# Edge mask of a graph attention layer written by indirect scatters of single values into two matrices in memory

## The chip, the cores and the metric

One core of one Trainium2 chip (trn2) runs the whole program. The metric is the device time of one execution in microseconds (us). TensorE is PE in the profile (PEld its weight loads), VectorE is DVE, ScalarE is ACT, GpSimd is POOL, SyncE is SP; a q behind an engine's name is its sequencer.

## The reference

The part that matters here is the edge mask of the attention. There are 384 nodes and 6144 edges with a source, a destination and a type.

```python
w = jax.nn.softplus(edge_type_weights)                 # 4 weights
mask = jnp.full((N, N), -jnp.inf)                      # N = 384
mask = mask.at[src, dst].set(w[edge_type - 1])         # 6144 edges, the last one wins
diag = jnp.diagonal(mask)
mask = mask.at[idx, idx].set(jnp.where(jnp.isneginf(diag), w[3], diag))
q, k, v = x @ wq.T + bq, x @ wk.T + bk, x @ wv.T + bv
q2, k2, v2 = (a second projection of each, split into 16 heads of 64)
attn = softmax(q2 @ k2.T / 8 + mask)                   # the mask is the same for all heads
out = (attn @ v2) @ wo.T + bo
```

Layer norms stand before this layer and before the one behind it, a mixture of four experts (two of them per token), which the change doesn't touch.

## The kernel before, in words

The work is one list of instructions for each engine; semaphores set the order between engines.

All weight matrices are 1024 wide and are read in blocks of 128 rows, 512 KB each in fp32. One block is one *unit*. SP loads the block into a slot of `raw` (L431). ACT and DVE split it into a high and a low fp16 half in `xn` (L1159, L1458, the helper `w_part`, called two units ahead as `w_ahead`). SP turns both halves with one DMA transpose into `w` (L425), which it issues as soon as DVE's half is written. PE then makes the product of the unit: 24 matmuls of 128x384 at L705 (`product`). ACT and DVE bring it back from the accumulator (L1190, L1516, L1522) as the high and low halves of q, k or v.

- *Outer projections*: 24 units (0 to 23), in four rounds of six. The first round is written out, the others are hardware loops.
- *Inner projections*: `inner_phase(r, ...)` for r = 0 to 7, three units each (24 to 47). Phase 0 has only the projections; from phase 1 on, the attention of the phase before is worked into the products (`att_step`): two matmuls make a score (L810, L812), DVE adds `negmask` to it (L1623), ACT takes the exponential. The second score operands are laid out by four small DMAs of POOL per phase (`stack_q`, `stack_k`, L619 to L629).

The mask is made beside this, in four steps.

1. Each edge has the key 384 * src + dst. The edges are in 48 batches of 128. POOL copies the keys of a batch along rows of `keyb` (L586), PE turns them (`key_turns`, L717), DVE compares each edge's key with the later ones of its batch (`compare_keys`, L1531, four batches a group, 12 groups) and gets `later`, the number of later edges with the same key in the same batch. All of this lies in the first round (`keys_per_unit`).
2. In rounds 1 to 3, DVE makes two one-hot matrices per batch (`oh_src`, L1565 and L1578; `oh_dst`, L1566 and L1579), the second scaled with a power of two that holds batch number and type, zero for an edge with a later twin. PE adds their product into three accumulator banks: three matmuls of 128x384 per batch (`add_batch`, L730), 16 batches a round, between the units' products. Six more matmuls bring in the diagonal (L722).
3. In phase 0, DVE reads the three banks (`read_edge_sums`, L1603, L1604, L1607): the exponent of a sum tells the last batch and its type. 18 instructions of 128x384.
4. POOL adds the four parts of each third of the mask (`add_types`, L610), mixed with `stack_q(0)` and `stack_k(0)` on its queue. PE's phase 1 begins with a wait for step 3.

The four type weights come by a small DMA of ACT's queue (`etw`, L1141). In the first round DVE and ACT make their softplus (L1548, L1549, L1200, L1202).

Of the kernel before, what the change touches and what calls it, by code (L numbers as in the profile page):

```python
# [18 lines left out]
P = 128  # L19
F32 = mybir.dt.float32  # L20
# [16 lines left out]
def gnn_moe_kernel(nc, x_d, src_d, dst_d, etype_d, etw_d, wq, bq, wk, bk, wv, bv, wiq, biq,  # L37
# [21 lines left out]
    with ExitStack() as ctx:  # L59
# [13 lines left out]
        edge_bank = [bank[4], bank[5], bank[7]]  # L73
# [42 lines left out]
        diag_w = sb("diag_w", [P, P], BF16)  # L116
        diag_col = sb("diag_col", [P, T, N], BF16)
# [3 lines left out]
        batch_i = sb("batch_i", [P, NB], I32)  # L121
        batch_e = sb("batch_e", [P, NB])
# [4 lines left out]
        keep = sb("keep", [P, NB])  # L127
        expo = sb("expo", [P, NB])
        val_i = sb("val_i", [P, NB], I32)
        val = sb("val", [P, NB])  # L130
        OH = 4
        oh_src = [sb(f"oh_src{i}", [P, N], BF16) for i in range(OH)]
        oh_dst = [sb(f"oh_dst{i}", [P, N], BF16) for i in range(OH)]
        etyp = sb("etyp", [P, T, N], I32)

        type_part = keyb[:].rearrange("p b c -> p (b c)")[:, 0:T * 4 * N].rearrange("p (t k n) -> p t k n", t=T, k=4)
# [71 lines left out]
        tok_f = sb("tok_f", [P, NE * ST])  # L208
        xn_dram = nc.dram_tensor("normed_rows", [N, D], F32).ap()
# [28 lines left out]
        oh_ready = sem("oh_ready")  # L238
        oh_used = sem("oh_used")
        edges_summed = sem("edges_summed")  # L240
        mask_step = sem("mask_step")
        types_ready = sem("types_ready")
        mask_ready = sem("mask_ready")
        soft_a = sem("soft_a")
        soft_b = sem("soft_b")
# [69 lines left out]
        keys_per_unit = [0, 2, 2, 2, 3, 3]  # L315
# [233 lines left out]
        def _(pool):  # L549
# [14 lines left out]
            pool.iota(batch_i[:], pattern=[[4, NB]], base=32, channel_multiplier=0)  # L564
# [17 lines left out]
            pool.tensor_copy(batch_e[:], batch_i[:]).then_inc(consts, 1)  # L582
# [18 lines left out]
            pool.tensor_copy(upper16[:], upper[:])  # L601
# [1400 lines left out]
```

## Time and profile before

| what | value |
|---|---|
| median of 3 runs | 584.13 us (579.74 to 585.11) |
| the profiled execution: its own time | 586.42 us |
| its span, first to last instruction | 584.7 us |
| PE busy | 534.1 us (91%) |
| DVE busy | 411.4 us (70%) |
| ACT busy | 269.8 us (46%) |
| POOL busy | 94.7 us (16%) |
| mean granted clock of TensorE | 0.965 |

1.7 us of the profiled execution lie outside its span, and it is 2.3 us above the median. Busy times are sums over the span; what ends a stage has to be read from the chain of waits and from rows of that stage. The DMA share is the sum of the times that packets took over 16 engines' time, and can pass 1 where packets overlap.

### The profile page before, as it was taken

To read this page: it belongs to the slowest core of one execution; us is meant where nothing else is said; L and a number is where in the kernel's file an instruction comes from. 1 tells how busy PE (TensorE), PEld (TensorE's weight loads), DVE (VectorE), ACT (ScalarE), POOL (GpSimd) and SP (SyncE) were. 2 spreads that over 40 slices of the span, in tenths; PEclk is the share of its full clock that TensorE was granted. 3 is DMA by queue.
4 is the path that set the end of the run, shared out by engine and by line. 5 is a ranking of instruction groups with operands and counts; after the bars stand their busy time and mean duration, and the time that the engine had idled before them with its cause. 6 is when DMAs were issued, how large, how long until landed. Compare 5 with 4: busy or idle time off the path is not lost.

```text
span 584.7 us, 11641 instructions
## 1 busy us (share of the span) xinstructions
PE 534.1 (91%) x4062; PEld 373.4 (64%) x4062; DVE 411.4 (70%) x938; ACT 269.8 (46%) x461; POOL 94.7 (16%) x116
## 2 busy tenths in 40 slices
PE   7988999999969999999989688896999999999985
PEld 6754666666536666666657356753888887788851
DVE  6878767676857766776676655796776766766785
ACT  4441333223437777777775301423554645645530
POOL 3810000000571100110010001041001010000791
PEclk7998999999979999999999889898999999999998
DMA  8687788788876777667763591287679879877912
GB/s 302 185 207 171 187 205 196 195 207 203 186 189 158 169 173 190 157 165 171 192 158 73 115 216 28 111 213 217 199 225 266 245 205 299 237 205 233 323 52 108
DMA packets 179759, 110.22 MB, mean 189 GB/s; under 512 B 123836, under 2 KB 164996, under 8 KB 179720
## 3 DMA queue, kind: packets, MB, share of 16 engines
q1 hardware_dynamic: 175200, 97.01, 64.3%
q0 software_dynamic: 3248, 9.64, 5.4%
q10 hardware_dynamic: 1272, 3.07, 1.4%
q8 instruction: 22, 0.36, 0.3%
q14 instruction: 17, 0.14, 0.1%
HBM read 73.72 MB, written 6.09 MB: 137 GB/s over the span
## 4 chain that ended last, share of the span: by engine, by line
PE 60%; DVE 13%; issue 7%; ACT 7%; DMA 6%; POOL 5%; ACTq 0%; POOLq 0%; DVEq 0%; SPq 0%
PE bank L705 27%; PE bank L1052 12%; PE bank L1066 6%; PE bank L730 4%; PE bank L681 3%; ACT xn L1159 3%; DVE xn L1458 2%; PE bank L834 2%; DMA keyb<-normed_rows,tok 2%; DMA w<-xn 2%; DMA raw<-in_L_gnn_wq 1%; DVE same L1531 1%; PE bank L1114 1%; DVE pt L1452 1%; PE bank L1036 1%
## 5 line engine op out<-in xcount | busy, mean ns | idle before, releaser
L1052 PE MATMUL bank<-xn,w 128*128 128x240 f16 x800 | 101.7, 266 | 0.6 <-DVE kt_hi L1932 0.4
L705 PE MATMUL bank<-xt_hi,w 128*128 128x384 f16 (+1 forms) x416 | 98.9, 317 | 1.3 <-DMA w<-vt_hi 1.0
L1458 DVE SCALAR_TENSOR_TENSOR xn<-raw,xn 128x1024 f16<-128x1024 f32 x53 | 66.5, 1257 | 22.0 <-ACT xn L1159 21.6
L1052 PEld LDWEIGHTS bank<-xn,w 128*128 128x128 f16 x800 | 77.9, 98 | 5.8 <-DVE kt_hi L1932 0.8
L1297 ACT ACTIVATE w<-raw 128x1024 f16<-128x1024 f32 x45 | 47.1, 1053 | 51.2 <-PE bank L1052 30.3
L1718 DVE SCALAR_TENSOR_TENSOR w<-raw,w 128x1024 f16<-128x1024 f32 x45 | 55.4, 1236 | 19.6 <-ACT w L1297 19.3
L705 PE MATMUL bank<-xt_lo,w 128*128 128x384 f16 (+1 forms) x208 | 64.7, 317 | 0.0
L1159 ACT ACTIVATE xn<-raw 128x1024 f16<-128x1024 f32 x53 | 55.5, 1051 | 9.1 <-DMA w<-xn 9.1
L705 PEld LDWEIGHTS bank<-xt_hi,w 128*128 128x128 f16 x416 | 40.0, 99 | 26.1 <-DMA w<-vt_hi 1.3
L705 PE MATMUL bank<-qt_hi,w 128*128 128x384 f16 x128 | 37.6, 339 | 6.4 <-DVE keyb L1607 6.4
L1052 PE MATMUL bank<-negmask,w 128*128 128x240 f16 x160 | 42.5, 266 | 0.0
L1516 DVE TENSOR_SCALAR y<-bank,bias 128x384 f32<-128x384 f32 x32 | 19.7, 615 | 32.3 <-ACT vt_hi L1190 10.0
L1223 ACT ACTIVATE probs<-masked,negmax 128x384 f32<-128x384 f32 x48 | 29.5, 614 | 20.1 <-DVE negmax L1623 18.6
L705 PE MATMUL bank<-keyb,w 128*128 128x384 f16 x192 | 37.7, 350 | 1.2 <-DVE keyb L1452 1.2
L705 PE MATMUL bank<-vt_hi,w 128*128 128x384 f16 x128 | 35.8, 326 | 0.0
L610 POOL TENSOR_TENSOR negmask<-negmask,keyb 128x384 f32<-128x384 f32 x12 | 15.1, 1261 | 123.0 <-DVE keyb L1607 122.3
L705 PE MATMUL bank<-kt_hi,w 128*128 128x384 f16 x128 | 34.8, 326 | 0.0
L1218 ACT ACTIVATE pt<-bank 128x384 f16<-128x384 f32 x48 | 23.2, 484 | 19.5 <-PE bank L681 19.3
L1066 PE MATMUL bank<-qt_hi,vt_lo 128*128 128x512 f16 (+1 forms) x80 | 26.6, 394 | 2.7 <-DVE qt_lo L1944 2.7
L705 PEld LDWEIGHTS bank<-keyb,w 128*128 128x128 f16 x192 | 19.4, 104 | 13.8 <-issue 3.1
L705 PEld LDWEIGHTS bank<-xt_lo,w 128*128 128x128 f16 x208 | 20.6, 99 | 12.0 <-issue 0.5
L1623 DVE CUSTOM_DVE_ANT_0 masked<-bank,negmask 128x384 f32<-128x384 f32 x48 | 25.9, 540 | 3.3 <-PE bank L812 3.3
(270 smaller groups left out, 1057.1 us busy)
## 6 DMA issues: line engine op xcount, KB each, us to landing
raw<-in_L_ffn_w SPq DMA_DIRECT2D x62, 512.0 KB, 4.7
raw<-in_L_gnn_wq SPq DMA_DIRECT2D x8, 512.0 KB, 3.9
raw<-in_L_gnn_wk SPq DMA_DIRECT2D x8, 512.0 KB, 4.4
raw<-in_L_gnn_wv SPq DMA_DIRECT2D x8, 512.0 KB, 4.4
raw<-in_L_gnn_wiq SPq DMA_DIRECT2D x8, 512.0 KB, 4.1
raw<-in_L_gnn_wik SPq DMA_DIRECT2D x8, 512.0 KB, 4.3
raw<-in_L_gnn_wiv SPq DMA_DIRECT2D x8, 512.0 KB, 4.1
raw<-in_L_gnn_wo SPq DMA_DIRECT2D x8, 512.0 KB, 4.0
```

Of the source, the lines that this page charges most:

```text
L705: mm = pe.matmul(acc, w[wi][:, k, :], act[ai][:, k, :], start=(k == 0 and wi == 0 and ai == 0), stop=(k == KD - 1 and wi == 1))
L730: mm = pe.matmul(edge_bank[t][:, 0:N], oh_src[n % OH][:, P * t:P * (t + 1)], oh_dst[n % OH][:], start=False, stop=False)
L1052: mm = pe.matmul(bank[which][:, 0:CAP], w[wi][:, k, :], xe[ai][:, k, :], start=(k == 0 and wi == 0 and ai == 0), stop=(k == KD - 1 and wi ...
L1066: mm = pe.matmul(out_bank[2 * st + half][0:rows_, :], ht[j % 2][hi_][:, P * st:P * st + rows_], w[wi][:, 512 * half:512 * (half + 1)], sta ...
L1159: act.activation(nat[:, 0, :], raw[k][:], ACT.Copy, scale=W_SCALE).then_inc(w_hi, 1)
L1218: act.activation(pt[kk % 2][0][:].rearrange("p t c -> p (t c)"), turn_bank(f"P{kk}", first, r)[:, 0:N], ACT.Copy).then_inc(t3_hi, 1)
L1223: act.activation(probs[k % 3][:], masked[k % 2][:], ACT.Exp, scale=-1.0, bias=negmax[:, k:k + 1], accum_out=rowsum[:, k:k + 1]).then_inc(p ...
L1297: act.activation(wb[b][0][:].rearrange("p k c -> p (k c)"), raw[slot][:], ACT.Copy, scale=W_SCALE).then_inc(f_hi, 1)
L1458: dve.scalar_tensor_tensor(out=nat[:, 1, :], in0=raw[k][:], scalar=W_SCALE, in1=nat[:, 0, :], op0=ALU.mult, op1=ALU.subtract).then_inc(w_l ...
L1516: dve.tensor_scalar(y, (acc or acc_bank[k % 2])[:, 0:N], scale, b, ALU.mult, ALU.add).then_inc(y_ready, 1)
L1623: dve.tensor_tensor_reduce(out=masked[k % 2][:], in0=score_bank[k % 2][:, 0:N], in1=negmask[:, k % 3, :], scale=1.0, scalar=3.0e38, op0=AL ...
L1718: dve.scalar_tensor_tensor(out=wb[b][1][:].rearrange("p k c -> p (k c)"), in0=raw[slot][:], scalar=W_SCALE, in1=wb[b][0][:].rearrange("p k ...
```

## The change

Steps 2 to 4 of the mask go. In their place, two matrices of 384 x 384 values lie in the chip's main memory, each with 128 spare places behind it. The first is filled by a DMA from `negmask` (1e30 off the diagonal, minus the softplus weight of the last type on it), the second with zeros. DVE works out for each edge the place it is written to: its key, or a spare place if `later` says that a twin follows in the batch. POOL then issues 48 indirect scatters of 128 single fp32 values each, one per batch: the first 24 batches in order into the first matrix, the last 24 into the second. Two scatters into the same matrix must not overtake each other, so each waits for the one before it in its matrix. Afterwards POOL reads both matrices back, and DVE copies every value of the second that isn't zero over the first, which gives `negmask`.

- The 12 groups of comparisons are spread over rounds 0 and 1, two in unit 1, then one a unit, and run in the order 0, 6, 1, 7, ..., so that both matrices can be served from the start.
- Rounds 0 and 1 are written out on DVE and PE; rounds 2 and 3 are loops.
- The softplus moves to the head of ACT's list, ahead of its first layer norm work, behind a wait for `etw`.
- `edge_values` (some 14 small DVE instructions) stands in DVE's list in unit 0, ahead of its work for the product.
- Both halves of the mask are waited for by DVE between phase 0 and phase 1 (`mask_in`). PE's wait for the types goes.
- On POOL, `stack_q(0)` and `stack_k(0)` now stand behind all scatters and both read-backs.

```diff
@@ sizes and order @@
-        keys_per_unit = [0, 2, 2, 2, 3, 3]
+        keys_per_unit = [[0, 2, 1, 1, 1, 1], [1, 1, 1, 1, 1, 1]]
+        GROUPS = NB // 4
+        group_of = [n // 2 + (GROUPS // 2 if n % 2 else 0) for n in range(GROUPS)]
+        mask_dram = [nc.dram_tensor(f"edge_mask{c}", [N * N + P, 1], F32).ap() for c in range(2)]
+        mask_rows = [m[0:N * N, :].rearrange("(t p n) o -> p t (n o)", t=T, p=P) for m in mask_dram]
@@ POOL @@
+            pool.memset(masked[0][:], 0.0)
+            pool.memset(negmask[:].rearrange("p t n -> p (t n)"), ABSENT).then_inc(fill_ready, 1)
...
+            pool.dma_start(mask_rows[1], masked[0][:].unsqueeze(1).to_broadcast([P, T, N])
+                           ).then_inc(mask_written[1], 16)
             pool.wait_ge(edge_step, 1)
-            for n in range(NB // 4):
+            for n in group_of:
                 pool.tensor_copy(keyb[:, 4 * n:4 * n + 4, :],
...
-            link(pool.memset(diag_col[:], 0.0))
-            pool.affine_select(out=diag_col[:], in_=diag_col[:], compare_op=ALU.not_equal, fill=1.0, base=0,
-                               pattern=[[-P, T], [1, N]], channel_multiplier=-1)
+            pool.wait_ge(base_ready, 1)
+            pool.dma_start(mask_rows[0], negmask[:]).then_inc(mask_written[0], 16)
...
-            def add_types(t):
-
-                pool.wait_ge(types_ready, t + 1)
-                for k in range(4):
-                    ins = pool.tensor_tensor(negmask[:, t, :], negmask[:, t, :], type_part[:, t, k, :], ALU.add)
...
+            def write_batch(c, b):
+
+                pool.wait_ge(mask_written[c], 16 * (b % (NB // 2) + 1))
+                pool.indirect_dma_start(mask_dram[c], bass.IndirectOffsetOnAxis(ap=place[:, b:b + 1], axis=0),
+                                        val[:, b:b + 1], None).then_inc(mask_written[c], 16)
+
+            for n in range(0, GROUPS, 2):
+                pool.wait_ge(places_ready, n + 2)
+                for j in range(4):
+                    for c in range(2):
+                        write_batch(c, 4 * group_of[n + c] + j)
+            for c, dst in enumerate((negmask[:], over)):
+                pool.wait_ge(mask_written[c], 16 * (NB // 2 + 1))
+                pool.dma_start(dst, mask_rows[c]).then_inc(mask_in, 16)
...
-            add_types(0)
-            stack_q(0)
-            add_types(1)
-            stack_k(0)
-            add_types(2)
-            for r in range(1, KD):
+            for r in range(KD):
                 stack_q(r)
                 stack_k(r)
@@ PE @@
-            def add_batch(it, n):
-
-                pe.wait_ge(oh_ready, 16 * it + (n - 15))
-                for t in range(T):
-                    mm = pe.matmul(edge_bank[t][:, 0:N], oh_src[n % OH][:, P * t:P * (t + 1)], oh_dst[n % OH][:],
-                                   start=False, stop=False)
-                mm.then_inc(oh_used, 1)
...
+            for it in range(2):
+                for k in range(1 - it, 6):
...
+                        outer_unit(it, k)
+                    for _ in range(keys_per_unit[it][k]):
+                        key_turns(n)
+                        n += 1
...
             inner_phase(0, 4, 0, True, False, False)
-            pe.wait_ge(types_ready, T)
+            pe.wait_ge(keys_compared, GROUPS)
@@ ACT @@
+            act.wait_ge(etw_in, 16)
+            act.activation(sp_a[:], etw[:], ACT.Abs).then_inc(soft_step, 1)
+            act.wait_ge(soft_step, 1)
+            act.activation(sp_b[:], sp_a[:], ACT.Exp, scale=-1.0).then_inc(soft_step, 1)
+            act.wait_ge(soft_step, 2)
+            act.activation(sp_c[:], sp_b[:], ACT.Ln, bias=1.0).then_inc(soft_step, 1)
@@ DVE @@
                 ins.then_inc(keys_compared, 1)
+                part = slice(4 * group_of[n], 4 * group_of[n] + 4)
+                dve.wait_ge(keys_compared, n + 1)
+                link(dve.scalar_tensor_tensor(out=kept[:, part], in0=later[:, part], scalar=0.5, in1=key_off[:, part],
+                                              op0=ALU.is_lt, op1=ALU.mult), mask_step)
+                dve.tensor_scalar(place[:, part], kept[:, part], spare[:, 0:1], None, ALU.add).then_inc(places_ready, 1)
+
+            def edge_values():
+
+                dve.wait_ge(soft_step, 3)
...
+                dve.wait_ge(fill_ready, 1)
+                for t in range(T):
+                    ins = dve.scalar_tensor_tensor(out=negmask[:, t, P * t:P * (t + 1)], in0=ident[:],
+                                                   scalar=nsoft[:, 3:4], in1=off_diag[:], op0=ALU.mult, op1=ALU.add)
+                ins.then_inc(base_ready, 1)
...
-                dve.tensor_scalar(oh_src[n % OH][:], iota[:], edge[:, 0, ds(b, 1)], None, ALU.is_equal)
-                dve.tensor_scalar(oh_dst[n % OH][:], iota[:], edge[:, 1, ds(b, 1)], val[:, ds(b, 1)],
-                                  ALU.is_equal, ALU.mult).then_inc(oh_ready, 1)
...
+            for it in range(2):
                 for k in range(6):
                     w_ahead(it, k)
+                    if it == 0 and k == 0:
+                        edge_values()
+                    for _ in range(keys_per_unit[it][k]):
+                        compare_keys(c)
+                        c += 1
+                    outer_unit(it, k)
...
-            dve.wait_ge(edges_summed, 1)
+            dve.wait_ge(consts, 2)
             inner_phase(0, 4, 0, False, False)
+            dve.wait_ge(mask_in, 32)
+            dve.copy_predicated(negmask[:].rearrange("p t n -> p (t n)"),
+                                over.rearrange("p t n -> p (t n)").bitcast(I32),
+                                over.rearrange("p t n -> p (t n)")).then_inc(mask_ready, 1)
             inner_phase(1, 4, 1, True, False)
```

## Rows read from the trace of the kernel before

**Rows 1.** The chain that ended last, merged, in order of time, outer projections (start us, us, what).
```profile
34.31 1.26 issue
59.75 3.90 PE bank L705 x24
63.65 1.46 PE bank L730 x9
79.74 0.97 PE bank L730 x6
```
**Rows 2.** Busy time, granted clock, DMA share and GB/s by stretch.
```profile
26.50:34.50 8.00, 7.31 (x47) 4.66 (x48) 6.58 (x33) 1.09 (x4) 4.36 (x11) 1.00 1.07 251
58.30:148.00 89.70, 89.70 (x554) 54.01 (x553) 62.84 (x142) 26.83 (x36) 0.00 (x0) 1.00 0.83 198
166.60:170.60 4.00, 4.00 (x14) 2.27 (x15) 1.61 (x2) 1.77 (x2) 3.83 (x4) 0.50 1.03 254
```
**Rows 3.** Timeline of SP, transposes of units 2, 3, 4, 10 and 27.
```profile
22.51 2.05 SPq L425 DMA_TRANSPOSE w<-vt_hi  x1
25.73 3.45 SPq L425 DMA_TRANSPOSE w<-xn  x1
30.15 3.56 SPq L425 DMA_TRANSPOSE w<-xn  x1
66.81 1.92 SPq L425 DMA_TRANSPOSE w<-xn  x1
156.58 1.78 SPq L425 DMA_TRANSPOSE w<-xn  x1
```
**Rows 4.** Timeline of PE and DVE around the start of phase 1.
```profile
166.57 0.50 PE L705 MATMUL bank<-qt_hi,w 128*128 128x384 f16 x1 [6.40 <-DVE keyb L1607]
170.95 0.56 DVE L1623 CUSTOM_DVE_ANT_0 masked<-bank,negmask 128x384 f32<-128x384 f32 x1 [1.48 <-PE bank L812]
```
**Rows 5.** Timeline of ACT at the start, and the landing of its small DMAs (issues by line).
```profile
9.57 0.60 ACT L1149 ACTIVATE xt_hi<-bank 128x512 f16<-128x512 f32 x1 [2.74 <-PE bank L692]
34.28 1.28 ACT L1202 ACT_TABLE_LOAD   x1
etw<-_L_gnn_edge_type_weights ACTq DMA_DIRECT2D x1, 2.0 KB, 8.1
```
**Rows 6.** Groups of instructions by line and shape, 16 to 240 us (busy us, mean ns).
```profile
L1531 DVE SCALAR_TENSOR_TENSOR same<-bank,edge,upper 128x128 f32<-128x128 f32 x48 | 13.4, 346 | 2.2 <-PE bank L717 2.1
L1607 DVE TENSOR_SCALAR keyb<-etyp,nsoft 128x384 f32<-128x384 int32 x12 | 5.8, 541 | 0.1
L1557 DVE TENSOR_SCALAR keep<-later 128x48 f32<-128x48 f32 x1 | 0.2, 178 | 0.0
```
**Rows 7.** Timeline of POOL: two gathers issued one behind the other.
```profile
386.72 1.11 POOL L649 DMA_INDIRECT keyb<-normed_rows,tok  x1 [4.88 <-DVE tok L1787]
388.14 0.95 POOL L649 DMA_INDIRECT keyb<-normed_rows,tok  x1 [0.30 <-issue]
```
**Rows 8.** DMA queues and issues, 158 to 160 us (packets, MB, share of 16 engines; us to landing).
```profile
q1 hardware_dynamic: 1656, 0.42, 113.7%
...
q_stack<-q POOLq DMA_DIRECT2D x1, 48.0 KB, 3.2
```
**Rows 9.** The same, 176 to 177.5 us, with no packet in it.
```profile
DMA packets 0, 0.00 MB, mean 0 GB/s; under 512 B 0, under 2 KB 0, under 8 KB 0
...
q_stack<-q POOLq DMA_DIRECT2D x1, 48.0 KB, 1.8
```
**Rows 10.** Packets by queue: 7 to 11 us, then 195 to 290 us.
```profile
q10 hardware_dynamic: 201, 0.03, 3.9%
q0 software_dynamic: 640, 0.98, 4.7%
```
**Rows 11.** Gathers of 128 rows of 4 KB: all of them, then the one at 407 us.
```profile
keyb<-normed_rows,tok POOLq DMA_INDIRECT x10, 8.4
...
keyb<-normed_rows,tok POOLq DMA_INDIRECT x1, 4.4
```

More of the change, by code:

```diff
@@ L126, in gnn_moe_kernel @@
         later = sb("later", [P, NB])
-        keep = sb("keep", [P, NB])
-        expo = sb("expo", [P, NB])
-        val_i = sb("val_i", [P, NB], I32)
-        val = sb("val", [P, NB])
[L131 to L136, printed above, removed]
+        kept = sb("kept", [P, NB])
+        spare_i = sb("spare_i", [P, 1], I32)
+        spare = sb("spare", [P, 1])
+        key_off = sb("key_off", [P, NB])
+        place = sb("place", [P, NB], I32)
+        val = sb("val", [P, NB])
+        val_part = sb("val_part", [P, 4, NB])
+        off_diag = sb("off_diag", [P, P])
+        over = keyb[:].rearrange("p b c -> p (b c)")[:, 0:T * N].rearrange("p (t n) -> p t n", t=T)
         same = sb("same", [P, 8 * P])
@@ L716, in key_turns @@
                 for j in range(4):
-                    mm = pe.transpose(score_bank[n % 2][:, P * j:P * (j + 1)], keyb[:, 4 * n + j, :], ident[:])
+                    mm = pe.transpose(score_bank[n % 2][:, P * j:P * (j + 1)], keyb[:, 4 * group_of[n] + j, :], ident[:])
                 mm.then_inc(keys_turned, 1)
-            def diagonal(start):
-                for t in range(T):
-                    mm = pe.matmul(edge_bank[t][:, 0:N], diag_w[:], diag_col[:, t, :], start=start, stop=not start)
-                if not start:
-                    mm.then_inc(edges_summed, 1)
-            def add_batch(it, n):
-                pe.wait_ge(oh_ready, 16 * it + (n - 15))
-                for t in range(T):
-                    mm = pe.matmul(edge_bank[t][:, 0:N], oh_src[n % OH][:, P * t:P * (t + 1)], oh_dst[n % OH][:],
-                                   start=False, stop=False)
-                mm.then_inc(oh_used, 1)
             pe.wait_ge(ident_ready, 1)
@@ L1573, in round_, with outer_unit @@
+            def outer_unit(it, k):
+                n, i = k // 2, k % 2
+                y_part(it, k, bias[:, n, i:i + 1] if isinstance(it, int) and it == 0 else bias[:, n, ds(2 * it + i, 1)],
+                       ybuf[k % 2][:], W_BACK, 6 * it + (k + 1))
+                y_lo(6 * it + (k + 1), 6 * it + (k + 1), ybuf[k % 2][:], proj["qkv"[n]][0][:, 2 * it + i, :],
+                     proj["qkv"[n]][1][:, 2 * it + i, :])
+            c = 0
+            for it in range(2):
                 for k in range(6):
@@ L1574, in round_ @@
                     w_ahead(it, k)
-                    for _ in range(per_unit[k]):
-                        if static and n < OH:
-                            b = n
-                            dve.tensor_scalar(oh_src[n % OH][:], iota[:], edge[:, 0, b:b + 1], None, ALU.is_equal)
-                            dve.tensor_scalar(oh_dst[n % OH][:], iota[:], edge[:, 1, b:b + 1], val[:, b:b + 1],
-                                              ALU.is_equal, ALU.mult).then_inc(oh_ready, 1)
-                        else:
-                            one_hots(it, n)
-                        n += 1
@@ L1611, in att_step @@
+                    for _ in range(keys_per_unit[it][k]):
+                        compare_keys(c)
+                        c += 1
+                    outer_unit(it, k)
+            with dve.Fori(2, 4) as it:
+                for k in range(6):
+                    w_ahead(it, k)
+                    outer_unit(it, k)
             def att_step(r, par, k, scores, tail, first):
@@ L1615, in att_step @@
                     dve.wait_ge(scored, a + 1)
-                    if first and k < T:
-                        dve.wait_ge(mask_ready, k + 1)
+                    if first and k == 0:
+                        dve.wait_ge(mask_ready, 1)
                     if not (first and k < 2):
```

132 lines of the change are left out of this document (34 added, 98 removed).

## The prediction

> **What bounds the kernel now.** I read the chain of waits first. From 58 to 148 us it is PE and nothing else: a product of 3.90 us, then the one-hot matmuls of three batches, 1.46 us, or of two, 0.97 us [rows 1]. That is 0.162 us a matmul in the chain; the mean of one in the groups is twice that, because matmuls overlap. The reader should see that whatever leaves PE here shortens the kernel until something else is late. What is next is in the stretches: the 16 DMA engines have a share of 0.83 over the same 90 us [rows 2], since each unit moves 512 KB in and turns 512 KB. The third view is SP's timeline, with the transposes' start times: they mark when each unit's weights come. From unit 10 to 27 they are (156.58 - 66.81) / 17 = 5.28 us apart [rows 3]. At the start of phase 1 the chain leaves PE: PE sits idle 6.40 us until DVE has read the sums (L1607), then runs at a granted clock of 0.50, the 1.2 GHz level, for 4 us [rows 2, 4]. The first use of the mask is DVE's at 170.95 us [rows 4]; I take this as the place at which to compare, since everything behind it is the same work in both kernels.
>
> **What goes.** PE loses 144 one-hot matmuls, 144 x 0.162 = 23.4 us, and the six of the diagonal, 6 x 0.162 = 1.0 us. All of it was in the chain. DVE loses 96 one-hots, hidden behind PE, and 18 reads of 128x384 in phase 0 (L1607 alone 12 x 0.54 us [rows 6]), which made PE's idle time. POOL loses its additions, hidden.
>
> **What takes PE's place.** Without the one-hots a unit can't be shorter than 3.90 us on PE. DMA: 5.28 x 0.83 = 4.4 share-us a unit. Where transposes stood back to back, 4.42 us apart and each holding SP for 3.5 us [rows 3], the share was 1.07 [rows 2], so 4.4 / 1.07 = 4.1 us a unit is the floor of the DMA engines. Latency: the product that ended at 63.65 [rows 1] released ACT, DVE and then the transpose at 66.81 [rows 3], 3.2 us later; a transpose lands 4.3 us after its start in a quiet moment [rows 8], about 5 with the engines full, and two products fit between: (3.2 + 5 + 0.1) / 2 = 4.15 us. So I take 4.3 us for a unit without comparisons. With a group of comparisons DVE has four of L1531 at 0.27 us apart plus two small operations of 0.18 us with their waits [rows 6], 1.7 us, and waits for PE's four turns of keys, 0.45 us, before it takes up the product. DVE's wait for ACT is covered by that, so the transpose starts 4.5 us after the product instead of 3.2: (4.5 + 5 + 0.1 - 0.45) / 2 = 4.6 us a unit. PE itself needs 3.90 + 0.45 = 4.35 there. I take 4.5.
>
> **What the start costs.** ACT now waits for `etw` before anything else. It was issued at 2.2 us and took 8.1 us to land [rows 5], so 10.3 us. Then three small activations with their semaphores, 0.75 us, and the table load of the logarithm, 1.28 us [rows 5], which moves here from the first round, where it stood in the chain as 1.26 us of issue [rows 1]. ACT's first layer norm work starts at 12.4 instead of 9.57 us [rows 5]. ACT is nearly gapless from there to the first product, so the first transpose comes 2.5 us late, at 25.0. `edge_values`, 14 operations of some 0.2 us, 3 us with waits, pushes the next one to 30.3 where 28.2 was due; unit 4, behind two groups, comes at 36.0 and unit 5 at 40.0.
>
> **The sum for the projections.** From unit 5 at 40.0, nine units at 4.5 give unit 14 at 80.5; 13 at 4.3 give unit 27 at 136.4. It was 156.58 [rows 3]. Its landing, 4.6 us later, lets phase 1 start at 141.0, where it was 166.57 [rows 4]. If the mask were there, the first use would be at 143, 28 us early.
>
> **The mask's path.** It is a chain of its own now: 24 pairs of scatters, each waiting for the one before in its matrix. The nearest row to an issue is a gather of POOL: 1.11 us, the next 1.42 us behind it [rows 7]. So two take 2.8 us of POOL, and a pair can't be faster than 2.9 us. From issue to landing nothing shows a scatter of single values. From below: a small copy of POOL lands 1.8 us after its start with the DMA engines idle [rows 9], less than the 2.9 us that POOL needs. From above: a gather of 128 whole rows lands after 4.4 us in a quiet moment and 8.4 in the median [rows 11]. Between the ends the neighbourhood decides. The same small copy took 3.2 us when issued into a transpose, and in 158 to 160 us, with the copy already issued, every packet was of SP's queue [rows 8]. I read that as: POOL's packets wait until the transpose has passed. Now the engines will be full, each unit a transpose of some 2.5 us (2037 packets at the 828 a us of [rows 8]) and then a load, some 1.5 us. Both scatters of a pair are issued in 2.8 us, beside one transpose, and land behind it. So I take one pair per unit, 4.3 to 4.5 us.
>
> The Trainium skill, page DMA: Bandwidth & Descriptors, section Queues, rings and completion order, says that each DMA engine takes turns between queues at the end of each packet; by it a scatter would slip in between the packets of a transpose and the pair would take about 3 us, my first rival. Rows 8 speak against it.
>
> The chain starts when two groups are compared and the first matrix is filled, with DVE ready at 28 and some 6 us for issue and landing: at 34. 24 pairs at 4.4 us end at 139.5. Reading back is two copies, 1.1 us of issue each and some 5 us to land (by the 4.4 us of a 512 KB gather [rows 11]): 146. DVE's copy over 1152 columns takes 1.5 us, a little under three times the 0.54 us of 384 [rows 6]. The mask stands at 147.5. Meanwhile `stack_q(0)` and `stack_k(0)` wait on POOL behind all this; they are issued by 144 and land by 147.2, so PE's score is held as long. DVE's wait holds back the split of unit 29, whose product comes 10 us behind the first score: it has its weights in time. So the first use is at about 148.5 instead of 170.95, 22.5 us early. PE will again have stood idle for some 5 us and start at the 1.2 GHz level, as before, so nothing is won there.
>
> **What the scatters cost the DMA engines.** 6144 packets of 4 bytes. Lower end: the smallest packets at the start, mostly 16 bytes read into SBUF, 201 of them for 3.9% of 16 engines over 4 us, 12 ns each [rows 10]; that is 0.2 us per pair. Upper end: POOL's packets of 1.5 KB, 640 for 4.7% of 16 engines over 95 us, 112 ns each [rows 10]; 1.8 us per pair, all of it in a stage that DMA fills. I take some 20 ns, near the lower end by size, which is within the 4.3 us. The four whole-matrix copies are 0.59 MB each, 2.7 us of all engines by the same 112 ns; two of them lie behind the outer stage.
>
> The Trainium skill, same page, section Specifications, says that transfers under 512 bytes make the engine read, modify and write. It speaks against this change, and with it a write into memory could cost like the upper end; the result would be the second rival's. No row of this trace shows such a write.
>
> **The rivals.**
> *Hidden chain.* POOL's packets slip in, a pair takes 3 to 3.6 us, the chain ends by 121, and only the projections count: first use at 143, and with PE never idle the 3.5 us of slow clock are won too, together 31 us. Against it: rows 8.
> *Dear packets.* At 112 ns a unit's DMA work is 4.4 + 1.8 = 6.2 share-us, 5.8 us a unit. Mask at 34 + 24 x 5.8 + 8 = 181, first use 11 us later than before: 595. At 60 ns it is 5.0 us and 162, still 8 us faster.
> *Long chain (slower).* The wait of each scatter for the one before is the price; it decides from the pair time at which the mask is as late as before: (170 - 34 - 8) / 24 = 5.3 us. That is only 0.9 us above my 4.4. A pair that needs 6.5 us, because single writes land late or DVE's work holds up POOL's issue, gives 34 + 156 + 8 = 198, 27 us later: 611. A pair that misses every second gap takes 8.8 us: 253, 82 us later, 666. For it: the median gather landed after 8.4 us [rows 11]. Against it: each carried 512 KB and most stood behind another.
>
> **How the numbers follow.** The profiled execution took 586.42 us, 2.3 above the median, so differences are laid on the median of 584.13. One pair per unit (0.45): 584.1 - 22.5 = 562, 556 to 569 for 0.2 us more or less per unit over 27 units. Hidden chain (0.20): 553. Dear packets (0.09): 575 to 595. Long chain (0.22): 595 to 666. The rest (0.04), units that stay near 5 us for a reason that I don't see: 572 to 580. The range 552 to 604 takes in the first three and the long chain up to a pair of 6.2 us, and leaves out some 0.16. A change of 1% is about what a measurement of this kernel can tell from none. Faster by more: 0.45 + 0.20 + 0.05 = 0.70. Within 1%: 0.07. Slower: 0.23.
>
> **What would show it.** Transposes of units 15 to 27 4.3 us apart; starts of POOL's scatters in pairs, one pair per transpose, 48 of them ending near 140; PE idle some 5 us in phase 1, released by POOL's copies or by DVE's mask. Wrong if the pairs come closer than 4 us, if they come further apart than 5.3 us, if the transposes stay 5 us apart while PE has gaps (packets too dear), or if the first layer norm work on ACT doesn't move to 12.4.

## The result

| | before | after |
|---|---|---|
| median of 20 runs | 583.56 us | 577.38 us |
| ratio, 95% interval | | 0.9907 [0.9882, 0.9931] |
| span of the profiled execution | 584.7 us | 575.5 us |
| mean granted clock | 0.965 | 0.964 |
| PE, DVE, ACT, POOL busy | 534.1, 411.4, 269.8, 94.7 us | 507.2, 383.6, 270.0, 129.0 us |
| first use of the mask, DVE | 170.95 us [rows 4] | 163.76 us |

The change gains 6.2 us by the medians, 5.4 by the ratio, where 22.5 were forecast. Some executions are slower at a lower granted clock; the ratios leave these out and the medians don't, and of the traces of soft_late, three_sp and before_soft, which are of that kind, only rows of the first 35 us are used.

PE lost 26.9 us of busy time, yet the span fell by 9.2. The chain of waits says where the rest is. The page gives its shares, and the chain in order of time gives the pieces (start us, us, what):

```profile
DMA edge_mask<-val,place 19%; PE bank L1032 12%; PE bank L704 12%; PE bank L1046 6%; PE bank L680 3%; ACT xn L1146 3%; PE bank L814 2%; DMA w<-xn 2%; DVE xn L1439 1%; DMA etw<-_L_gnn_edge_type_weights 1%; PE bank L1094 1%; DVE pt L1433 1%; 
```

```profile
2.19 7.62 DMA etw<-_L_gnn_edge_type_weights
...
35.25 4.77 DMA edge_mask<-val,place
...
152.64 2.17 DMA edge_mask<-val,place
154.81 0.28 issue
155.09 0.79 POOL keyb L617
155.88 0.56 POOL q_stack L623
...
157.46 4.06 DMA k<-k
```

Where PE stood in rows 1, scatters stand now, from 35.25 to 154.81 us: 24 pairs in 119.6 us, 4.98 us each. Behind the last come the second read-back, then the stack copies, one behind the other on POOL's queue. PE's and DVE's timelines show what this holds up, beside rows 4:

```profile
160.84 1.44 DVE L1633 COPY_PREDICATED negmask<-keyb 128x1152 f32<-128x1152 int32 x1 [14.64 <-DMA keyb<-edge_mask]
161.66 0.48 PE L790 MATMUL bank<-k,q 128*128 128x384 f16 x1 [11.86 <-DMA k<-k]
163.76 0.55 DVE L1578 CUSTOM_DVE_ANT_0 masked<-bank,negmask 128x384 f32<-128x384 f32 x1
```

PE was idle 11.86 us, where it was 6.40 before and some 5 were forecast, and starts at the lower clock level, 1.2 GHz: 0.50 in 154 to 162 us, as in rows 2. The stretches of the projections (columns as in rows 2):

```profile
40.00:84.00 44.00, 40.30 (x255) 25.12 (x253) 34.63 (x118) 13.76 (x18) 18.73 (x18) 1.00 1.03 225
84.00:142.00 58.00, 51.74 (x311) 29.59 (x311) 29.53 (x38) 20.83 (x28) 25.04 (x24) 1.00 1.06 233
```

PE, at 89.70 of 89.70 us before [rows 2], has gaps now, and the DMA share rose from 0.83 to 1.06. I read from this that DMA holds the projections; beside them runs the scatter chain, which is longer still. SP's timeline, where rows 3 had units 2, 3 and 27, shows units 2, 4, 14 and 27:

```profile
26.04 2.04 SPq L423 DMA_TRANSPOSE w<-vt_hi  x1
...
36.83 3.15 SPq L423 DMA_TRANSPOSE w<-xn  x1
...
83.86 3.36 SPq L423 DMA_TRANSPOSE w<-xn  x1
...
141.91 3.74 SPq L423 DMA_TRANSPOSE w<-xn  x1
```

(Not shown: unit 3 at 31.50, unit 5 at 40.70.) Between units 14 and 27 a unit takes 58.05 / 13 = 4.47 us, 5.28 before. It moves the same bytes (233 GB/s for 4.47 us, 198 for 5.28), yet makes 58.0 x 1.06 / 13 = 4.7 share-us, not the 4.4 of before: a packet takes longer when the engines are full. Last, the scatters themselves, by their line:

```profile
L607 POOL DMA_INDIRECT edge_mask<-val,place x48: 962/967/1934, 35.3 to 152.6; - x48
its engine sat idle before it (us, times) until:
  DMA edge_mask<-val,place: 62.1, 29
...
DMA to landing us min/median/max: 3.4/4.3/5.5
```

and the DMA queues in 35 to 155 us:

```profile
q1 hardware_dynamic: 56493, 26.93, 101.9%
q0 software_dynamic: 1536, 0.03, 1.0%
```

A scatter holds POOL for 0.97 us and lands after 4.3, counted from its start. It makes 1536 / 48 = 32 packets, and they cost 0.010 x 16 x 120 / 1536 = 12.5 ns each: next to nothing. By their sizes in the trace 16 are of 32 bytes, which is room for eight of the 128 values each, and 16 of 4 bytes.

### The profile page after: what moved, and what is told of

Same layout as the page of the kernel before. It is cut to its first block, busy times and chain, and to the rows that moved or that the text cites. A ratio compares the mean times of both kernels' runs of the same rounds, so it can differ in the third digit from the quotient of the medians.

```text
span 575.5 us, 11173 instructions
## 1 busy us (share of the span) xinstructions
PE 507.2 (88%) x3912; PEld 355.3 (62%) x3912; DVE 383.6 (67%) x855; ACT 270.0 (47%) x462; POOL 129.0 (22%) x155
## 4 chain that ended last, share of the span: by engine, by line
PE 42%; DMA 23%; DVE 13%; issue 8%; ACT 7%; POOL 5%; ACTq 1%; POOLq 0%; DVEq 0%
DMA edge_mask<-val,place 19%; PE bank L1032 12%; PE bank L704 12%; PE bank L1046 6%; PE bank L680 3%; ACT xn L1146 3%; PE bank L814 2%; DMA w<-xn 2%; DVE xn L1439 1%; DMA etw<-_L_gnn_edge_type_weights 1%; PE bank L1094 1%; DVE pt L1433 1%; PE bank L1016 1%; DMA expert_rows<-keyb 1%; PE bank L691 1%
## 5 line engine op out<-in xcount | busy, mean ns | idle before, releaser
L704 PE MATMUL bank<-xt_hi,w 128*128 128x384 f16 (+1 forms) x416 | 97.2, 314 | 12.8 <-DMA w<-xn 6.4
L1439 DVE SCALAR_TENSOR_TENSOR xn<-raw,xn 128x1024 f16<-128x1024 f32 x53 | 65.0, 1227 | 20.7 <-ACT xn L1146 20.4
L1278 ACT ACTIVATE w<-raw 128x1024 f16<-128x1024 f32 x45 | 47.1, 1053 | 51.2 <-PE bank L1032 30.3
L607 POOL DMA_INDIRECT edge_mask<-val,place x48 | 50.7, 1057 | 70.3 <-DMA edge_mask<-val,place 62.1
L1497 DVE TENSOR_SCALAR y<-bank,bias 128x384 f32<-128x384 f32 x32 | 19.7, 614 | 30.3 <-ACT kt_hi L1177 8.8
L648 POOL DMA_INDIRECT keyb<-normed_rows,tok x10 | 11.3, 1134 | 87.6 <-PE bank L1016 80.9
L1046 PE MATMUL bank<-qt_hi,vt_lo 128*128 128x512 f16 (+1 forms) x80 | 25.4, 379 | 3.2 <-DVE qt_lo L1900 3.2
L1046 PE MATMUL bank<-w,vt_hi 128*128 128x512 f16 (+1 forms) x120 | 27.5, 379 | 0.1
L1433 DVE TENSOR_TENSOR pt<-bank,pt 128x384 f16<-128x384 f32 x48 | 26.5, 551 | 1.8 <-ACT pt L1199 1.3
```

What stands on the lines that cost most here:

```text
L607: pool.indirect_dma_start(mask_dram[c], bass.IndirectOffsetOnAxis(ap=place[:, b:b + 1], axis=0), val[:, b:b + 1], None).then_inc(mask_writ ...
L704: mm = pe.matmul(acc, w[wi][:, k, :], act[ai][:, k, :], start=(k == 0 and wi == 0 and ai == 0), stop=(k == KD - 1 and wi == 1))
L1046: mm = pe.matmul(out_bank[2 * st + half][0:rows_, :], ht[j % 2][hi_][:, P * st:P * st + rows_], w[wi][:, 512 * half:512 * (half + 1)], sta ...
L1278: act.activation(wb[b][0][:].rearrange("p k c -> p (k c)"), raw[slot][:], ACT.Copy, scale=W_SCALE).then_inc(f_hi, 1)
L1433: dve.tensor_tensor(lo_part, src, hi_part, ALU.subtract).then_inc(t3_split, 1)
L1439: dve.scalar_tensor_tensor(out=nat[:, 1, :], in0=raw[k][:], scalar=W_SCALE, in1=nat[:, 0, :], op0=ALU.mult, op1=ALU.subtract).then_inc(w_l ...
```

## The experiments

Two questions: what makes a pair 4.98 us long, and would the forecast time come if the chain were out of the way? All kernels are the changed one with the edit shown, unless said.

### What sets the step of the chain

**one_matrix**: all 48 scatters go into one matrix, one behind the other, and nothing is merged.

```diff
-        group_of = [n // 2 + (GROUPS // 2 if n % 2 else 0) for n in range(GROUPS)]
+        M = 1
+        group_of = [n // M + (GROUPS // M) * (n % M) for n in range(GROUPS)]
...
-                    for c in range(2):
+                    for c in range(M):
                         write_batch(c, 4 * group_of[n + c] + j)
```

> All 48 scatters go into one matrix, in batch order, so that each waits for the one before; one matrix is filled and read back and nothing is merged. If the chain of waits between scatters sets the time (theory), 48 x 4.6 us take the place of 24 x 5.0 us: the last scatter lands near 256 us instead of 155, and the kernel takes some 100 us more, about 677 us. If what costs is the traffic of the scatters or of the matrices (first rival), this one has the same scatters and a matrix less, and stays at 575 or below. If each scatter's own time is fixed at what POOL needs to issue it (second rival, 1.3 us), nothing changes either.

Measured: 630.28 us in one run, 50 us more and not 100. It holds two regimes in one trace. POOL's timeline at the seam, at which the last transpose before phase 1 has landed:

```profile
152.33 0.97 POOL L611 DMA_INDIRECT edge_mask<-val,place  x1 [3.49 <-DMA edge_mask<-val,place]
154.73 0.97 POOL L611 DMA_INDIRECT edge_mask<-val,place  x1 [1.43 <-DMA edge_mask<-val,place]
157.13 0.97 POOL L611 DMA_INDIRECT edge_mask<-val,place  x1 [1.43 <-DMA edge_mask<-val,place]
```

From 35.28 to 152.33 us there are 25 steps, 4.68 us each. From there to 207.44, with a DMA share of 0.01 instead of 1.05, there are 22, 2.50 us each. The same instruction lands after 4.2 us in the median beside SP's traffic and after 2.1 without it. The fixed price that I had expected all the way isn't fixed. DVE, ACT and PE stand still in the second regime too (0.00 us busy from 155 to 205), so the seam alone doesn't say that it is SP's traffic that costs; the times of the packets do.

Here is a pair of scatters of the changed kernel beside the transpose of unit 23, first on SP's and POOL's timelines, then the DMA queues in 127 to 128.5 us and in 128.5 to 129.2:

```profile
124.19 3.29 SPq L423 DMA_TRANSPOSE w<-xn  x1
125.20 0.97 POOL L607 DMA_INDIRECT edge_mask<-val,place  x1 [3.29 <-DMA edge_mask<-val,place]
126.47 0.97 POOL L607 DMA_INDIRECT edge_mask<-val,place  x1 [0.30 <-issue]
...
q1 hardware_dynamic: 1596, 0.41, 127.4%
...
q1 hardware_dynamic: 288, 0.11, 119.5%
q0 software_dynamic: 64, 0.00, 6.6%
```

In one_matrix's quiet regime a scatter's packets (queue q0) start 1.56 us after it. Here they would be due at 126.8 and 128.0, yet up to 128.5 there are none, while 1596 packets of SP's queue pass; then come all 64, as the transpose ends. Its 2048 packets of 256 bytes run from 126.7 to 128.9. This pair is no exception: of one_matrix's scatters, 18 came due in the first 90% of a transpose's packets, and for all 18 at least 95% of these had passed before half of the scatter's had gone. In the changed kernel it is 30 of 34. What holds them back, the engines or something ahead of them, isn't shown.

**quiet**: all 12 groups are compared in unit 1, and SP holds back unit 4's transpose until both matrices are read back. Its total (633.96 us) holds that wait and means nothing.

```diff
-        keys_per_unit = [[0, 2, 1, 1, 1, 1], [1, 1, 1, 1, 1, 1]]
+        keys_per_unit = [[0, 12, 0, 0, 0, 0], [0, 0, 0, 0, 0, 0]]
@@ SP, ahead of the transpose of unit u @@
+                if isinstance(u, int) and u == 4:
+                    sp.wait_ge(mask_in, 32)
```

> All 12 groups are compared in unit 1, and SP waits with the transpose of unit 4 until both matrices have been read back, so most of the chain runs with no other traffic. The total is longer by the wait and says nothing; the time between pairs does. Theory (scatters stand behind transposes and loads): a scatter lands 2.2 to 3 us after its start and a pair takes 2.9 to 3.3 us, what POOL needs to issue two. Rival (the time is the scatter's own, its writes into memory): 4.3 us to land and some 5 us a pair, as now.

The scatters by their line:

```profile
L609 POOL DMA_INDIRECT edge_mask<-val,place x48: 962/967/1758, 35.2 to 99.9; - x48
...
  DMA edge_mask<-val,place: 2.4, 2
...
DMA to landing us min/median/max: 2.1/2.2/3.8
```

POOL waited 2.4 us in all for a scatter to land, where the changed kernel waits 62.1. Two scatters into one matrix could be 2.5 us apart, which is POOL's own time for the pair. So the dependence of each scatter on the one before costs next to nothing by itself; beside transposes and loads it costs half of the 4.98 us.

**three**: three matrices, 16 steps of three scatters (and a third fill, a third read-back, a second merge on DVE).

```diff
-        group_of = [n // 2 + (GROUPS // 2 if n % 2 else 0) for n in range(GROUPS)]
+        M = 3
+        group_of = [n // M + (GROUPS // M) * (n % M) for n in range(GROUPS)]
```

> Three matrices of 16 batches each, merged by two predicated copies: 16 triples instead of 24 pairs. Theory (chain): a triple needs 3.8 us of POOL and as long as a pair to land, some 5 us; the chain ends near 118 us, off the path, and phase 1 starts when the transposed weights of unit 27 are in, near 146 us, 15 us ahead of the first score now, and 3 us more are saved since TensorE stays at its 2.4 GHz level: 558 to 562 us. Traffic rival: one more matrix filled and read back, no faster than 577. Stack rival (the four small copies of POOL behind the chain are what is late): they move with the chain, so it can't be told from the theory here.

Measured: 579.50 us, ratio 0.9917 [0.9874, 0.996]. The chain did what was expected: first scatter at 38.86, last at 121.02 us. Its last triple starts at 118.26, so a step is (118.26 - 38.86) / 15 = 5.29 us. One, two and three scatters a step give 4.68, 4.98 and 5.29, one trace each: one more adds 0.3 us. But the time didn't come (558 to 562 expected). The chain of waits, from the last scatter on:

```profile
117.14 4.82 DMA w<-xn
...
126.26 18.55 DMA w<-xn
```

A transpose took 18.55 us to land; in half_sp below they take 4.3 to 7.0. It was issued 4.2 us behind POOL's first read-back, and the three read-backs took 13.1, 14.3 and 12.2 us.

### What a read-back does to a transpose

**half**: two matrices (M = 2), but 24 of the 48 scatters are left out, so the mask is incomplete. The last scatter starts at 95.10 us.

```diff
             for n in range(0, GROUPS, M):
                 pool.wait_ge(places_ready, n + M)
-                for j in range(4):
+                for j in range(2):
```

> Left out: the scatters of every third and fourth batch of a group, 24 of the 48; everything else is as in the changed kernel. Theory (chain): the chain is half as long, ends near 95 us, and the kernel takes 558 to 562 us, as with three matrices. Traffic rival: half of the scatters' packets give back only what they cost the DMA engines; by 1.0% of the engines' time over 120 us that is 0.6 us. If the time falls well below that of three matrices, the third matrix or the scatters beside the outer stage cost something after all.

Measured: 571.91 us, ratio 0.9806 [0.976, 0.9853], again not the 558 to 562. POOL read back at 96.07 and 99.04 us, and the transposes beside it were late. SP's timeline:

```profile
98.81 4.98 SPq L425 DMA_TRANSPOSE w<-xn  x1
103.83 0.58 SPq L431 DMA_DIRECT2D raw<-in_L_gnn_wv  x1
104.51 10.00 SPq L425 DMA_TRANSPOSE w<-xn  x1
114.56 0.58 SPq L431 DMA_DIRECT2D raw<-in_L_gnn_wiq  x1
```

The transpose of 98.81 landed after 14.6 us and the next held SP for 10.00 us (3.5 is usual [rows 3]). Between 105 and 110 us the engines are called busy (share 1.07), and yet move 92 GB/s where the changed kernel's projections move 225 to 233:

```profile
q0 software_dynamic: 81, 0.34, 61.7%
q1 hardware_dynamic: 460, 0.12, 45.4%
```

A packet of a read-back takes 0.617 x 16 x 5 / 81 = 0.61 us there, of 4.2 KB on average.

**half_x** asks whether it is the freshly written memory or the second queue: as half, but POOL's two copies read x, so no mask is used.

```diff
-                pool.dma_start(dst, mask_rows[c]).then_inc(mask_in, 16)
+                pool.dma_start(dst, x_d[:, 0:N].rearrange("(t p) n -> p t n", p=P)).then_inc(mask_in, 16)
```

> The kernel of e3 (24 of the 48 scatters left out), but the two copies that POOL issues at its end read 384 rows of x instead of the two matrices, so the mask is not used. In e3 the second of the copies landed after 13.6 us and the transposes beside it after up to 14.6 us; one copy of x alone, beside a transpose, had cost that transpose only 1.7 us (6.0 against 4.3). Theory A, two copies of 576 KB close together on a second queue are what slows the transposes, whatever they read: here too a transpose lands after 12 us or more and the span stays at 571 to 573. Rival B, reading the matrix memory just written is slow: here no transpose takes over 8 us, the copies land within 8, and the span falls to 562 to 565.

Measured: 574.62 us in one run, span 571.7. POOL issued its copies at 95.94 and 98.63. SP's timeline:

```profile
97.16 5.80 SPq L425 DMA_TRANSPOSE w<-xn  x1
103.00 0.58 SPq L431 DMA_DIRECT2D raw<-in_L_gnn_wv  x1
103.68 6.99 SPq L425 DMA_TRANSPOSE w<-xn  x1
```

The transpose of 97.16 landed after 12.4 us, the copies after 7.4 and 10.4. Theory A holds in this run, and its span too: the delay is there whether the copies read the matrices or x.

**probe** is the kernel before with three unused copies of x of the same size, one each from POOL, ACT and SP, 15 and 17 us apart; ACT's outer rounds are written out for it. POOL's part:

```diff
+            pool.wait_ge(mm_done, 12)
+            pool.dma_start(<part of keyb>, x_d[:, 0:N].rearrange("(t p) n -> p t n", p=P)).then_inc(probe_in[0], 16)
```

> The kernel before, with three copies added that nothing uses: each brings 384 rows of 1.5 KB of x from memory into SBUF, the size and shape of a mask read-back, one from POOL at about 85 us, one from ACT at about 100 us, one from SP just ahead of a transpose at about 119 us (ACT's outer rounds are written out for it). With three matrices and with half of the scatters a transpose issued beside POOL's read-backs took 18.6 and 14.6 us to land. Theory (two queues): a copy of another queue that is interleaved with a transpose makes both crawl; the transposes beside POOL's and ACT's copies take over 8 us, the one behind SP's own copy 5 to 7 us. Rival (memory): it is the matrices' memory, just written in single values, that reads slowly; then no transpose here takes more than 7 us.

Measured: 578.98 us in one run. The transpose issued 2.3 us behind POOL's single copy landed after 6.0 us (4.3 for the one before it), the ones behind ACT's and SP's after 5.2 each. The one issued 2.2 us ahead of ACT's copy took 7.6. So a single copy costs a neighbouring transpose up to some 3 us, on a second queue; the transposes don't land after 12 to 18 us as in half_x and three, nor after the 8 that I had expected. The probe's copies differ from half_x's in two ways, though: they are single, and the stage around them leaves the engines freer (share 0.83 [rows 2] against 1.06). Which of the two matters isn't settled.

**half_sp**: as half (24 scatters left out), but SP issues the two read-backs itself, one ahead of the transpose of unit 19 and one ahead of unit 20's, so that they stand in line with it.

```diff
@@ SP, ahead of the transpose of unit u @@
+                for c, at in enumerate((19, 20)):
+                    if at == u:
+                        sp.wait_ge(mask_written[c], 16 * 13)
+                        sp.dma_start(([negmask[:]] + over)[c], mask_rows[c]).then_inc(mask_in, 16)
@@ POOL @@
-                pool.dma_start(dst, mask_rows[c]).then_inc(mask_in, 16)
```

> Left out: 24 of the 48 scatters, as in the half kernel. The two read-backs are issued by SP, one each ahead of the transposes of units 19 and 20, instead of by POOL. Theory (two queues): SP's queue keeps transposes and copies apart, each read-back costs the 2.7 us that its bytes take, no transpose takes more than 8 us, and the kernel is 6 to 8 us faster than with half of the scatters and POOL's read-backs (571.9): 564 to 566. Rival (memory of the matrices reads slowly): the read-backs take as long as from POOL, transposes wait behind them: 571 to 573.

Measured: 568.29 us, ratio 0.9775 [0.9712, 0.9838], span 564.4; none of its transposes up to phase 1 took over 7.0 us to land, the second read-back 5.5. The time lies between the theory's 564 to 566 and the rival's 571 to 573. SP's timeline:

```profile
108.08 0.43 SPq L422 DMA_DIRECT2D negmask<-edge_mask  x1
108.61 4.74 SPq L429 DMA_TRANSPOSE w<-xn  x1
113.39 0.58 SPq L435 DMA_DIRECT2D raw<-in_L_gnn_wik  x1
114.02 0.43 SPq L422 DMA_DIRECT2D keyb<-edge_mask  x1
```

The edit changes more than the queue: in the traces SP's read-back is 384 packets of 1.5 KB, POOL's 128 of 4.6 KB (so in half, half_x, three and probe; ACT's copy in probe is of 1.5 KB too). Whether the second queue or the large packets slow the transposes is not shown.

**three_sp** does the same to three, with all 48 scatters.

```diff
@@ SP, ahead of the transpose of unit u @@
+                for c, at in enumerate((25, 26, 27)):
+                    if at == u:
+                        sp.wait_ge(mask_written[c], 16 * 17)
...
```

> Three matrices, and the three read-backs issued by SP, one each ahead of the transposes of units 25, 26 and 27. By the theory of the chain and of the two queues, phase 1 starts near 152 us, with 8 us for the read-backs, against 161.7 in the changed kernel: 566 to 570 us, and faster than three matrices read by POOL (579.5). Rival (memory): 577 to 582.

Measured: 571.43 us, ratio 0.9795 [0.9736, 0.9854], against three's 0.9917 [0.9874, 0.996]: apart from it, if barely. Half and half_sp aren't apart by their intervals; by the landings of their transposes they are.

### The start, and the stacks

**before_soft**: the kernel before with only the softplus moved to the head of ACT's list, behind `etw`.

```diff
+            act.wait_ge(etw_in, 16)
+            act.activation(sp_a[:], etw[:], ACT.Abs).then_inc(soft_b, 1)
...
-                    act.activation(sp_b[:], sp_a[:], ACT.Exp, scale=-1.0).then_inc(soft_b, 1)
```

> The kernel before with one part of the change: the softplus of the edge values on ACT ahead of the first LayerNorm, in place of DVE and a late ACT step. If the start is on the path, the first LayerNorm begins some 2 us later (11.6 against 9.6) and so does everything up to the end of the outer stage: 585 to 586 us, ratio 1.003 to 1.004. Rival, the start is covered by the weights' own landing or by the TensorE clock's ramp: 583.6, ratio 1.000.

Measured: 585.87 us, ratio 1.0036 [1.0002, 1.0071]: some 2 us as expected, just apart from none. ACT's first layer norm work is at 11.85 instead of 9.57, the first transpose at 26.41 instead of 22.51 [rows 3].

**soft_late**: the changed kernel with the softplus later, behind ACT's part of unit 1's weights.

```diff
-            act.wait_ge(etw_in, 16)
-            act.activation(sp_a[:], etw[:], ACT.Abs).then_inc(soft_step, 1)
...
@@ ACT, behind unit 1's weights @@
+            act.wait_ge(etw_in, 16)
+            act.activation(sp_a[:], etw[:], ACT.Abs).then_inc(soft_step, 1)
...
```

> The changed kernel, with ACT's softplus and its wait for the weights moved from the head of its list to the place behind its two weight tiles, where it stands idle for some 2.4 us. Theory: the start costs 2.8 us (first transpose at 26.04 instead of 22.51 us); the transpose comes back to about 23.5, the chain of scatters starts as much earlier and the kernel takes 2 to 3 us less than the changed one, ratio to before 0.985 to 0.988. Rival: the chain waits for its neighbours' traffic whatever its start, and the gain is lost: 0.990.

Measured: 576.20 us, ratio 0.9877 [0.9841, 0.9914]. The first transpose is at 21.28 instead of 26.04 us, the first scatter at 31.55 instead of 35.25. The ratio isn't apart from the changed kernel's, and its interval holds both the forecast and the rival's 0.990.

**two_best**: softplus late; SP reads both matrices back ahead of unit 29's transpose; the four stack copies of phase 0 go out on ACT's queue.

```diff
@@ ACT, phase 0 @@
+                        if m == 1:
+                            act.dma_start(q2_hi[i][1][0:DH, :], q2[i][1][DH:P, :]).then_inc(stacked_first, 16)
+                            act.dma_start(q2_hi[i][0][DH:P, :], q2[i][1][0:DH, :]).then_inc(stacked_first, 16)
...
@@ POOL @@
-            for r in range(KD):
+            for r in range(1, KD):
```

> The changed kernel, still with two matrices and all 48 scatters, but the softplus moved behind the second unit's turn, the read-backs issued by SP ahead of its turn 29, and the first four stack copies issued on ACT's queue, so that they don't stand behind the mask. If the last 48-scatter chain ends at 155 as before and only the stacks come forward: their wait of some 10 us on PE goes and the mask becomes the next bound at about 161, so 568 to 573. Rival, the stacks were not the bound but the mask is: 575 to 577, no difference.

Measured: 572.53 us, ratio 0.981 [0.9764, 0.9856], apart from the changed kernel's. The stacks aren't late any more; the mask is: the chain shows "154.87 7.07 DMA keyb<-edge_mask" right ahead of DVE's merge at 161.96. The chain of pairs was done by 150, but SP issued unit 28's transpose and a load first. The first use, 164.88, is no earlier than the changed kernel's 163.76, but PE was busy for 4.71 us of 154 to 162 us, at a clock of 1.00, where the changed kernel's was for 0.34, at 0.50, and its idle time is 6.75 us, not 11.86. PE had done more of the other work by then. The execution in this trace, 577.11 us, is the slowest of six and no faster than the changed kernel's 577.5, though, so the trace doesn't show where the median's gain comes from.

**three_best**: the same with three matrices, read back ahead of units 25, 26 and 27.

```diff
-        M = 2
+        M = 3
...
-                for c, at in enumerate((29, 29)):
+                for c, at in enumerate((25, 26, 27)):
```

> Three matrices (16 triples in place of 24 pairs, off the path by 121), the softplus late, the three read-backs issued by SP ahead of turns 25 to 27, the first four stacks on ACT's queue. The same with early softplus and stacks on POOL gave 571.4. Theory: 566 to 569, the two added edits giving 1 to 2 us each. Rival, what is left is the transposes on SP's queue alone (three read-backs of 6 us each stand in it), which the two edits don't touch: 570 to 572.

Measured: 569.51 us, ratio 0.9769 [0.9712, 0.9826], the lowest median with the whole mask, though not apart from two_best and three_sp; it beats the kernel before and the changed one. Its chain ahead of phase 1 has neither scatter nor stack left in it:

```profile
133.21 4.08 PE bank L711 x24
137.28 7.84 DMA w<-xn
145.17 4.07 PE bank L711 x24
```

The first use is at 154.08 us and the mean clock 0.979.

## Why the prediction was wrong

It was right in direction and wrong in size: 562 forecast, 577.4 measured. By its own steps:

- *What goes*: right. PE lost 26.9 us of busy time and its place in the chain.
- *The start*: first layer norm work at 11.71 for a forecast of 12.4 us; first transpose at 26.04 for 25.0; unit 3 at 31.50 for 30.3, unit 4 at 36.83 for 36.0, unit 5 at 40.70 for 40.0. Right within 1.2 us.
- *The unit*: 4.80 us from unit 5 to 14 ((83.86 - 40.70) / 9) for a forecast of 4.5, and 4.47 from 14 to 27 for 4.3. Unit 27 came at 141.9, not 136.4. I had named the bound, transposes and loads on full engines, but taken a unit's DMA work as a fixed 4.4 share-us; it grew to 4.7.
- *The mask's path*: **this term failed.** A pair took 4.98 us, not 4.4. 24 x 0.58 = 14.0 us, and 1.25 for the start (35.25 for 34), are the 15.3 us by which the first use missed 148.5. The tail came out to the tenth, from the last landing to the first use 163.76 - 154.81 = 9.0 us, forecast 148.5 - 139.5 = 9.0, and that is partly luck: the merged mask stood after 7.5 us where I had 8.0, and a split of weights and another operation of DVE stood between it and the first use, which I had not named.
- *Why 4.4*: my reading of rows 8, that POOL's packets wait until a transpose has passed, is borne out by the packets beside one_matrix. One step per transpose nearly is: one_matrix starts 25 scatters beside 25 transposes (36.68 to 146.11 us, 4.56 apart), the changed kernel 24 pairs beside 25 (36.83 to 146.38, 4.56 too). Pairs 2 to 12 start 4.85 us apart and the transposes of units 5 to 15 4.73; behind them it is 4.99 against 4.49, so the pairs fall behind. The last scatter (152.64) started 4.0 us behind its partner and stood alone. So some 24 x 0.16 = 4 us of the 14 are the unit's, which I had too short, and some 10 are gaps that pairs missed (an estimate from these rows). Why a pair misses one isn't shown. A step is the landing, counted from the scatter's start, and 0.3 us until the next starts (0.7 at every fourth).
- *The Trainium skill*, page DMA: Bandwidth & Descriptors, section Queues, rings and completion order, says that an engine takes turns between queues packet by packet. As far as packets show in the profile, these traces don't agree: beside a transpose the scatters' packets went last in 18 of 18 and 30 of 34 cases, and the pair isn't 3 us. The measurement decides. The same page's read-modify-write below 512 bytes isn't to be seen in the price: 12.5 ns a packet, at my lower end.
- *Sums*: my 6144 packets of 4 bytes are 768 of 32 bytes and as many of 4, so the cost of the scatters was smaller still than I took it. A transpose is 2048 packets, not 2037, and POOL's 640 of rows 10 are 320 of 3 KB and 320 of 4 bytes, not all of 1.5 KB. None of this moves the time.
- *Dear packets* and *long chain* (over 5.3 us a pair) didn't happen; the long chain was missed by 0.3 us a pair. The time itself lies where I had put the rest, 572 to 580 with a chance of 0.04, but not for its reason: the units didn't stay near 5 us.
- *Hidden chain, 553*: too good. Where the chain is out of the way, half_sp and three_best give 568.3 and 569.5, first use at 155.3 and 154.1 instead of 143. Two reasons, both in half_sp: unit 27 is at 146.0 (units 14 to 27 are 4.71 us apart, with two read-backs in SP's line), and the stacks have a path of their own that I had hidden behind the chain: from the product that ends at 146.9 over ACT, POOL and 4.4 us of DMA to the first score at 154.8. In the changed kernel that product (unit 25's) ends at 142.6, so by the same 7.9 us a pair of 4.4 would have had its first score at 150.5 and its first use near 151, some 20 us early: 564 rather than 562. That is an estimate; no run has such a pair.

The changed kernel's own read-backs were issued at 153.60 and 155.09, 3.8 us after SP had done with its last transpose before phase 1 (149.76), and collided with none. That is luck of its slow chain: the faster one, three, ran into the collision. A pair of 4.4 us would have issued them at some 140, between transposes, and I had priced them at 5 us there as if nothing could be in their way.

## What to carry to other kernels

A chain of small dependent DMAs is priced by its landing in the traffic that will surround it, not in a quiet row; count it in steps, and put more independent work into each step, since a second and a third scatter cost 0.3 us each where the step costs 4.7. Before shortening such a chain, ask what its end will then land beside: two or three bulk copies from POOL's queue made a transpose land 7 to 13 us later than the 5.5 that is the median in half_sp, and in the transposes' own queue they cost 1.2 us each (units 19 to 21 of half_sp, 5.94 and 5.46 us apart, against 4.47). Work queued behind a chain on the same engine (here the stacks) is part of the chain.

## What the hardware showed that I had not expected

- The same scatter lands after 2.1 us with idle DMA engines and after 4.2 to 4.3 beside transposes and loads, though its 32 packets use 1% of the engines; they go out when a transpose on SP's queue has all but passed.
- Two copies of 576 KB, 3 us apart, on POOL's queue (three copies in one kernel), beside a transpose on SP's: the transpose lands after 12.4, 14.6 and 18.6 us in three kernels, the copies after up to 10.4 and 13.6 in the first two. Beside a single copy of POOL's it took 6.0. In half the engines' share stays above 1 meanwhile, at 92 GB/s. The cause of that is open.
- Indirect writes of single values into main memory cost 12.5 ns a packet, and 128 of them make 32 packets.
